# Two dense product-key layers on eight cores: gate batches two down blocks later, and two picks moved from the down to the up projection

### Which function is being tuned?

```python
def ffn(x, Wq, keys, e_down, e_up):            # 4 heads, 2 x 128 keys, top 8, 4096 experts, d = 512
    q1, q2 = split((x @ Wq).reshape(b, t, 4, 2, 64))
    s1, i1 = top_k(q1 @ keys[:, :, 0], 8)
    s2, i2 = top_k(q2 @ keys[:, :, 1], 8)
    score, pk = top_k(s1[..., :, None] + s2[..., None, :], 8)
    idx = take_along_axis(i1[..., :, None] * 128 + i2[..., None, :], pk)
    hidden = silu(einsum('btd,bthkd->bthk', x, e_down[idx])) * relu(score)
    return einsum('bthk,bthkd->btd', hidden, e_up[idx])

def attn(u):                                    # rank 64, six butterfly levels
    return butterfly(u @ W_b_rank @ W_b_state) @ W_c_rank @ W_c_model + D_vec * u

x = x + 0.5 * ffn(layernorm(x))
x = x + attn(layernorm(x))
x = x + 0.5 * ffn(layernorm(x))
```

### Which lines change?

```diff
-GATES_AT = [8 + n * 7 // 4 for n in range(BATCHES)]
+GATES_AT = [10 + n * 7 // 4 for n in range(BATCHES)]
 CUT = [GATES_AT[d * NB] + 1 for d in range(ND)]
 AHEAD_AT = max(GATES_AT[-1] + 1, STEPS - NH)
 AHEAD = STEPS - AHEAD_AT
...
-        FLY_AT = [11 + 4 * lvl for lvl in range(LEVELS - HEAD_LEVELS)]
+        FLY_AT = [9 + 3 * lvl for lvl in range(LEVELS - HEAD_LEVELS)]
...
                     if i >= AHEAD_AT:
                         hidden_high(s, i - AHEAD_AT)
                         pick_hidden(s, i - AHEAD_AT + EARLY_PICKS - 1)
+                for v in hidden_beside(0):
+                    hidden_high(s, v)
                 pick_hidden(s, DOWN_PICKS - 1)
                 act.copy(xs_p, xs0[:]).then_inc(xs_up, 1)
                 for u in range(STEPS):
-                    for v in hidden_beside(u):
-                        hidden_high(s, v)
+                    if u:
+                        for v in hidden_beside(u):
+                            hidden_high(s, v)
```

### Where does the old version spend its time?

One profiled execution on the slowest core, in us unless ns is written; L12 is line 12 of the kernel. 1 busy time (PEld: TensorE's weight loads), 2 busy tenths in 40 slices (PEclk: granted clock), 3 DMA queues, 4 the chain that ended last, 5 costly groups with the idle time before them and its releaser, 6 DMA issues.

```text
span 444.4 us, 8563 instructions; the slowest of 8 cores (435.9 to 444.4 us)
## 1 busy us (share of the span) xinstructions
PE 391.3 (88%) x2173; PEld 348.9 (79%) x2173; DVE 358.1 (81%) x841; ACT 229.4 (52%) x573; POOL 248.9 (56%) x243
## 2 busy tenths in 40 slices
PE   5798949969799779999889889799999996989887
PEld 5798949969799558777667889799999994757765
DVE  3579967999467988999986689759745598999995
ACT  2333437647545555656642313467776655565561
POOL 2766733599959969889621100002324255989872
PEclk9698979989989989999999999889999999999999
DMA  7306680655445424556560123805553532444542
GB/s 210 114 1 196 188 274 8 189 173 140 159 143 161 123 65 147 186 152 171 173 239 3 47 97 98 268 18 192 201 175 115 177 119 63 133 119 138 168 145 96
DMA packets 30065, 62.02 MB, mean 140 GB/s; under 512 B 9846, under 2 KB 10486, under 8 KB 30016
## 3 DMA queue, kind: packets, MB, share of 16 engines
q1 hardware_dynamic: 20512, 54.05, 37.8%
q0 software_dynamic: 9504, 7.41, 6.3%
HBM read 79.21 MB, written 9.44 MB: 199 GB/s over the span
## 4 chain that ended last, share of the span: by engine, by line
PE 34%; DVE 17%; issue 15%; DMA 13%; POOL 11%; ACT 8%; DVEq 1%; ACTq 0%; POOLq 0%; SPq 0%
PE B L999 20%; PE O L1047 7%; DMA rows<-experts,idx 6%; DMA raw<-weights 5%; DVE w L876 5%; PE O L999 4%; DVE B L846 4%; POOL w L387 3%; DVE rows L830 3%; POOL hs L394 2%; ACT hot L547 2%; ACT w L509 2%; POOL rows L408 2%; POOL fw L422 2%; DMA hid<-query_weights 2%
## 5 line engine op out<-in xcount | busy, mean ns | idle before, releaser
L999 PE MATMUL O<-w,hs 128*128 128x512 f32 x576 | 139.3, 397 | 18.3 <-POOL hs L394 11.6
L999 PEld LDWEIGHTS O<-w,hs 128*128 128x128 f32 x576 | 107.0, 190 | 49.6 <-issue 28.1
L999 PE MATMUL B<-xT,w 128*128 128x384 f32 x768 | 143.4, 343 | 0.0
L999 PEld LDWEIGHTS B<-xT,w 128*128 128x128 f32 x768 | 136.2, 193 | 0.0
L408 POOL DMA_INDIRECT rows<-experts,idx x64 | 80.3, 1254 | 56.9 <-DVE share L776 37.4
L509 ACT CAST w<-raw 128x512 fp32r<-128x512 f32 x128 | 78.5, 618 | 21.8 <-DMA raw<-weights 21.3
L387 POOL TENSOR_TENSOR w<-raw,w 128x512 fp32r<-128x512 f32 x36 | 48.9, 1371 | 47.8 <-ACT w L509 47.5
L1047 PE MATMUL O<-hot 128*128 128x128 f32 x384 | 53.6, 299 | 17.8 <-ACT hot L547 16.8
L1047 PEld LDWEIGHTS O<-hot 128*128 128x128 f32 x384 | 51.2, 212 | 20.9 <-issue 20.9
L394 POOL TENSOR_TENSOR hs<-hid,hs 128x384 fp32r<-128x384 f32 x56 | 59.7, 1069 | 14.0 <-ACT hs L586 12.8
L876 DVE TENSOR_TENSOR w<-raw,w 128x512 fp32r<-128x512 f32 x60 | 64.3, 1072 | 1.1 <-ACT w L509 1.1
(11 more groups left out here) (100 smaller groups left out, 406.0 us busy)
## 6 DMA issues: line engine op xcount, KB each, us to landing
raw<-weights SPq DMA_DIRECT2D x64, 512.0 KB, 4.1
lows<-w SPq DMA_DIRECT2D x16, 512.0 KB, 5.9
w<-lows SPq DMA_DIRECT2D x16, 512.0 KB, 5.6
xres<-x SPq DMA_DIRECT2D x4, 256.0 KB, 5.9
hid<-query_weights SPq DMA_DIRECT2D x2, 512.0 KB, 8.7
rows<-last_expert POOLq DMA_DIRECT2D x2, 512.0 KB, 4.4
rows<-experts,idx POOLq DMA_INDIRECT x64, 4.1
y<-xres SPq DMA_DIRECT2D x4, 256.0 KB, 2.0
```

The lines of the kernel that those rows point to most:

```text
L999: ins = pe.matmul(out, lhs(a), rhs(b), start=first and k == 0, stop=last and k == 2)
```

### How fast was the old version?

| | before |
|---|---|
| median of 3 runs | 447.06 us (444.77 to 448.47) |
| profiled execution, slowest core | 445.99 us, span 444.4 us |
| spans of the 8 cores | 435.9 to 444.4 us |
| TensorE matmul busy | 391.3 us, 88% of the span |
| VectorE busy | 358.1 us, 81% |
| GpSimd busy | 248.9 us, 56% |
| ScalarE busy | 229.4 us, 52% |

### Did it help?

Change in run time: +1.8%.

| | before | after |
|---|---|---|
| time, median of 8 runs each | 447.0 us | 453.6 us |
| ratio after to before, 95% interval | | 1.0181 (1.0104 to 1.0257) |
| profiled execution, slowest core | 445.99 us, span 444.4 us | 452.63 us, span 451.1 us |
| VectorE busy, slowest core | 358.1 us | 362.1 us |
| GpSimd busy, slowest core | 248.9 us | 247.2 us |

The change made the kernel slower by 1.8%, where 6 us less had been forecast. The ratio leaves out executions in the chip's slower state and so is not the quotient of the two medians, and since in each execution after at least two cores were granted only some 0.91 of TensorE's clock or less (in the profiled one cores 6 and 7, 0.81 from about 145 to 290 us), which the change does not explain, the rows of after are those of core 1 (span 440.8 us, clock 0.985).

What follows compares the result with a forecast made beforehand. TensorE was held by ScalarE's placing copies and, in the up projections, by split hidden blocks following VectorE. Gains of 1 + 3 + 1.5 + 0.5 = 6 us gave 441.0 us, range 434.5 to 447.5.

Steps and rivals of the forecast that it cites:

- VectorE enters stage 1's up loop 3 to 5 us earlier: Passage to stage 1's up projection: two rounds go (7.1 us), gates come about 4.2 us later, so entry precedes 375.11.
- Blocks 2 to 5 no longer wait for the last pick: Start of the up projection: these hidden blocks stop waiting for the last pick; no separate size given.
- The up projections end about 3 us (stage 1) and 1.5 us (stage 0) earlier: Up projections: stage 1 ends near 437.5 instead of 441.2, about 3 us; stage 0 about 1.5 us, its branch needing the last pick.
- The first gates gain about 1 us: Stage 0's first gates: batches two blocks later run blocks 8 and 9 into the 6.44 us wait; about 1 us gained.
- The rival: Stage 0, blocks 9 to 21: five packed butterfly levels delay GpSimd's splits and gates; 452 us; slower by over 1% given 0.11.
- The two picks beside the up steps: Up projections: two more picks prolong VectorE's work; in stage 0 they give back most of the gain, leaving about 1.5 us.

### Why was the prediction wrong?

The main cause of the slowdown is a burst of GpSimd's work at the passage from the down to the up projections, for which VectorE pays, and VectorE sets the pace there. With two rounds fewer beside the last down steps (a round holds one pick's add and one hidden split), hidden blocks 2 to 5 are left to the passage, where before it was blocks 4 and 5, and with the earlier roundings GpSimd splits blocks 1 to 5 back to back, 4.87 us, just when VectorE has an add to do. The add took 5.8 us instead of 0.74 us, once in each stage. With the splits of four of these blocks cut to 8 of 384 columns the add took 1.97 us, VectorE entered the up projections 3.9 and 4.2 us earlier, these became 3.8 and 4.2 us shorter, and the time went from 1.8% above the kernel before to level with it (ratio 0.9987, 0.9967 to 1.0006). It did not go to the 6 us below that had been forecast: the up projections were then 4.7 us shorter than before together, but stage 0's down projection was still 2.1 us longer and began 2.6 us later.

Most of this price stays when the burst is moved. With the roundings alone put back behind the last down pick, the add took 1.95 us and VectorE entered the up projections 3.8 to 3.9 us earlier as well, but these became only 0.7 us shorter each: the four splits then stretched VectorE's instructions inside the up projection, and VectorE waited 1.2 to 4.0 us in each for rows that GpSimd gathers behind them.

Why the add waits: both of its tensors lie in SBUF, and where full splits followed one another beside it, it ended about 0.55 us after the last of them: after one split 1.95 us long, after five 5.8 us. The Trainium skill, "SBUF — State Buffer", section "Who interferes with whom", states that a VectorE instruction with two SBUF inputs contends with a GpSimd instruction that reads SBUF, and that the port pair they share is an exclusive lock. The trace agrees that the add waits, with 5.8 us against 0.74 us for the same add; but here it waited through five GpSimd instructions, although by the records, in which GpSimd's spans are rough, it began 0.36 us before the first of them (362.37 and 362.73).

Step by step:

- *VectorE enters stage 1's up loop 3 to 5 us earlier, since two rounds of 3.55 us go.* This is the step that failed. Counted from the last down matmul to the first projection that reads PSUM, VectorE entered after 12.0 us before and after 13.2 us with the change, on every core: 1.2 us later. With the short splits it was 9.0 us, 3 us earlier, as forecast. The two rounds did go; but the one add that was to stay took 5.79 us instead of the 1.94 us it takes in a round, and that undid the gain. In stage 0 VectorE did enter earlier, after 12.9 us instead of 14.2 (medians), and with the short splits after 9.0. A hint was in the rows: in each round that was to go, the add had taken 1.94 us beside a single split, against a mean of 0.74 us for the add into PSUM. A round was counted at 3.55 us without asking why its add was so long.
- *Blocks 2 to 5 no longer wait for the last pick: a gain at no price.* TensorE's waits for GpSimd's splits fell (8.8 to 11.6 us on a core before, 5.8 to 8.1 us after), but the price fell on VectorE. With the roundings alone put back the kernel took 448.2 us, ratio 1.0113; the whole change's 1.0181 has an interval (1.0104 to 1.0257) that holds this too, so the times do not order the two, and by stages the up projections differ by 0.7 us each.
- *The up projections end about 3 us (stage 1) and 1.5 us (stage 0) earlier.* Counted from the last down matmul they ended 1.9 and 1.4 us later. Without most of the burst they were 2.3 us shorter than before in each stage (79.4 to 77.1, 78.0 to 75.6), near the 4.5 us forecast for both together. The account of the picks, the last block that waits, and the branch was thus about right in sum, and what it had put at nothing is the burst. On the core shown for the kernel after, the entry at 370.77 us, the last long wait at 432.85 and the end at 437.38 look like the forecast's 370, 433 and 437.5; that is chance, since this core's last down matmul had ended 5.6 us before that of the core from which the forecast counted.
- *The first gates gain about 1 us.* No gain is clear of the scatter. The first wait of stage 0 was 3.0 to 6.4 us on the eight cores before, 4.5 us on average, and 2.9 to 4.8 us after, 4.1 us on average; with the roundings put back, which come long after these gates, it was 5.3 us. The placing copies did move back with the gates, as stated; the 6.44 us read from the slowest core was the longest of the eight. In stage 1 the wait stayed, 2.9 us.
- *The rival: packed levels hold up GpSimd and the time becomes 452 us.* Near the time, and for the smaller part the reason: stage 0's down projection grew by 2.4 us. But spacing alone is not it: at their old blocks 11 to 27, four apart, the levels gave 112.6 us there, and at 13 to 29, four apart and as far from the moved gates as before, 107.2 us, before's 107.0. The gates had been moved past the levels. Packed levels that move with the gates were not tried.
- *The two picks beside the up steps* were priced in the forecast, and putting them back was no cure: with eight picks beside the down steps again the up projections became 3.6 and 1.7 us shorter, and the down projections 7.2 and 5.5 us longer, ratio 1.0237.

What stays open: the hold on VectorE was removed by taking GpSimd's work away, not by moving the add's operands to PSUM with all the work in place; that was not tried, and after what came of putting the roundings back it is not shown that all 8 us would come of it. And which of GpSimd's products and which level meet in stage 0's down projection was not taken apart further.

### What carries over to other kernels?

When work of one engine is brought forward, ask what the engines that it releases will do at once, and beside which instructions of the engine that sets the pace: here a burst on GpSimd was paid for by VectorE, and moving the burst mostly changed the way in which it was paid. An instruction that takes 1.9 us in one place and 0.74 us in another holds a wait that no view of waits lists; find its neighbour before counting its time as work that goes. Starts on two cores can agree with a forecast by chance: count from a common event, such as the last matmul of the stage. Side work that was placed between other work belongs to that place: when the gates moved past the butterfly levels, the levels had to move by as much.

### What did the runs show of the hardware?

With five full splits in a row (1.0 us each), VectorE's add (`scalar_tensor_tensor` with two SBUF tensors) did not get in between them: it took 5.8 us and ended 0.55 us after the fifth. It is not always so. With the splits behind the first cut to 8 columns, the add ended 0.57 us after the first, full one, before any of the four short ones had ended, and the first two of these took 0.68 and 0.64 us where the last two took 0.19. With the roundings put back, VectorE's plain subtraction of two SBUF tensors got in between two full splits (0.90 us instead of 0.68; the split behind it took 1.47 us instead of 1.0, and the four together 5.02 us where five had taken 4.87), and the add right after it ended 0.56 us after the last: 157.18 + 1.51 = 158.69, GpSimd's end 153.11 + 5.02 = 158.13. What decides whether the whole run is waited for, these runs do not show. A wait of this kind shows as a longer instruction: VectorE counts as busy through all of the 5.8 us, and the view of waits has no row for it.
